# Two combining stages: the resident rows are added by TensorE with the identity instead of by GpSimd

## What was changed

`combine` loses its GpSimd program. TensorE adds the resident row to the bias in PSUM: a product of the identity with the tile opens the accumulation, and the product of gates and `b2` closes it. VectorE's second operation writes the result straight to the resident rows. The intermediate `total` shrinks from 25 tiles to 5, so VectorE's first operation also waits for the second of the group before. The column sums wait tile by tile, and the stores for the five tiles of their group.

```diff
@@ -1486,14 +1486,14 @@
 
 def combine(nc, name, r, q, experts, b2, out):
 
-    names = "b2_in gates_turned gatesT_kept bias_ready first second joined summed meaned out_stored" + "".join(f" y_in{g}" for g in range(NG))
+    names = "b2_in gates_turned gatesT_kept bias_ready first second summed meaned out_stored" + "".join(f" y_in{g}" for g in range(NG))
     E = experts
     with phase(nc, name, names) as k:
         s, sb = k.s, k.sb
         y_in = [s[f"y_in{g}"] for g in range(NG)]
         b2s = sb("b2", [E, D])
         y = sb("y", [T, NT, 2 * D])
-        total = sb("total", [T, NT, D])
+        total = sb("total", [T, U, D])
         gatesT = sb("gatesT", [E, U, T])
         turned = [k.banks[u // 4][0:E, (u % 4) * T:(u % 4 + 1) * T] for u in range(U)]
         bias = [k.banks[2 + u][0:T, 0:D] for u in range(U)]
@@ -1509,20 +1509,12 @@
                         sp.dma_start(y[p0:p1, U * g:U * (g + 1), :], pair_rows[g][p0:p1]).then_inc(y_in[g], 16)
                 if out is not None:
                     for g in range(NG):
-                        sp.wait_ge(s["joined"], g + 1)
+                        sp.wait_ge(s["second"], U * (g + 1))
                         for p0, p1 in ((0, SPLIT), (SPLIT, T)):
                             sp.dma_start(rows_of(out, g)[p0:p1], home[p0:p1, U * g:U * (g + 1), :]).then_inc(s["out_stored"], 16)
                     sp.wait_ge(s["out_stored"], 32 * NG)
                 sp.wait_ge(s["b2_in"], 16)
 
-            @block.gpsimd
-            def _(pool):
-                for g in range(NG):
-                    at = slice(U * g, U * (g + 1))
-                    pool.wait_ge(s["second"], U * (g + 1))
-                    nc.gpsimd.tensor_tensor(home[:, at, :], home[:, at, :], total[:, at, :], ALU.add).then_inc(s["joined"], 1)
-                pool.wait_ge(s["joined"], NG)
-
             @block.vector
             def _(dve):
                 for g in range(NG):
@@ -1530,13 +1522,16 @@
                     for u in range(U):
                         i = U * g + u
                         dve.wait_ge(s["bias_ready"], i + 1)
-                        nc.vector.scalar_tensor_tensor(total[:, i, :], y[:, i, 0:D], q.gates[:, i, 0:1], bias[u],
+                        if g > 0:
+                            dve.wait_ge(s["second"], U * (g - 1) + u + 1)
+                        nc.vector.scalar_tensor_tensor(total[:, u, :], y[:, i, 0:D], q.gates[:, i, 0:1], bias[u],
                                                        ALU.mult, ALU.add).then_inc(s["first"], 1)
                     for u in range(U):
                         i = U * g + u
                         dve.wait_ge(s["first"], i + 1)
-                        nc.vector.scalar_tensor_tensor(total[:, i, :], y[:, i, D:2 * D], q.gates[:, i, 1:2], total[:, i, :],
+                        nc.vector.scalar_tensor_tensor(home[:, i, :], y[:, i, D:2 * D], q.gates[:, i, 1:2], total[:, u, :],
                                                        ALU.mult, ALU.add).then_inc(s["second"], 1)
+                dve.wait_ge(s["second"], NT)
                 if out is None:
                     dve.wait_ge(s["summed"], 1)
                     nc.vector.tensor_scalar(q.mean[:], sums, 1.0 / N, None, ALU.mult).then_inc(s["meaned"], 1)
@@ -1554,8 +1549,8 @@
             @block.tensor
             def _(pe):
                 def sum_group(g):
-                    pe.wait_ge(s["joined"], g + 1)
-                    for u in range(U):
+                    for u in range(U):
+                        pe.wait_ge(s["second"], U * g + u + 1)
                         nc.tensor.matmul(sums, r.ones[:], r.nodes[:, U * g + u, :], start=False, stop=False)
 
                 pe.wait_ge(s["b2_in"], 16)
@@ -1570,7 +1565,8 @@
                         pe.wait_ge(s["gatesT_kept"], U * g + u + 1)
                         if g > 0:
                             pe.wait_ge(s["first"], U * (g - 1) + u + 1)
-                        nc.tensor.matmul(bias[u], gatesT[:, u, :], b2s[:], start=True, stop=True).then_inc(s["bias_ready"], 1)
+                        nc.tensor.matmul(bias[u], r.ident[0:T, 0:T], home[:, U * g + u, :], start=True, stop=False)
+                        nc.tensor.matmul(bias[u], gatesT[:, u, :], b2s[:], start=False, stop=True).then_inc(s["bias_ready"], 1)
                     if out is None and g > 0:
                         sum_group(g - 1)
                 if out is None:
```

## The program it belongs to

```python
# graph layer: x is the graph convolution, core its expert layer
core = zeros(N, D).at[tok_s].add(g_s[:, None] * (h2 + b2))   # two experts per row
y = x + core
mean = jnp.mean(y, axis=0)
var = jnp.mean((y - mean) ** 2, axis=0)
return (y - mean) * jax.lax.rsqrt(var + BN_EPS) * gamma + beta
...
# dense layer: cw holds two gates per row
h = gelu(xf @ w1 + bb1)
acc = acc + we[:, None] * (h @ w2 + bb2)
...
x = x + dense_layer(layernorm(x))
```

## Baseline

| what | before |
|---|---|
| median of 3 runs | 1651.88 us (1649.49 to 1655.81) |
| the profiled execution's own time | 1655.61 us |
| its span | 1653.6 us |
| TensorE matmuls busy | 1336.9 us (81%) |
| VectorE busy | 584.1 us (35%) |
| GpSimd busy | 739.7 us (45%) |
| mean granted TensorE clock, as a share of full speed | 0.794 |

### Its profile

The page is one execution under the profiler, slowest core; times in us unless marked ns, Lnnn a source line. Parts: engine busy times, 40 slices in busy tenths (PEclk is TensorE's granted clock), DMA queues, the critical chain, the costliest instruction groups (busy, mean ns, idle before and its releaser), DMA issues. The chain is left out here.

```text
span 1653.6 us, 26296 instructions
## 1 busy us (share of the span) xinstructions
PE 1336.9 (81%) x7655; PEld 1144.4 (69%) x7655; DVE 584.1 (35%) x1737; ACT 309.0 (19%) x820; POOL 739.7 (45%) x729
## 2 busy tenths in 40 slices
PE   3967988589796978888726999999967645999986
PEld 3755778568585776767714998999955534888874
DVE  5542433412213131311483333333335663221214
ACT  2500010020211102020302332333311312122111
POOL 2064443257666666750022555555523012555543
PEclk9956665579596978878556999999977656999995
DMA  3232127123323332320204888887744113666658
GB/s 101 87 102 67 52 73 235 33 70 106 92 87 93 89 97 83 105 74 17 78 0 151 262 260 279 294 261 250 250 125 97 47 31 96 207 207 215 209 161 232
DMA packets 141724, 222.23 MB, mean 134 GB/s; under 512 B 18410, under 2 KB 90502, under 8 KB 141659
## 3 DMA queue, kind: packets, MB, share of 16 engines
q1 hardware_dynamic: 108779, 137.10, 26.6%
q0 software_dynamic: 32880, 84.30, 17.3%
HBM read 189.32 MB, written 37.55 MB: 137 GB/s over the span
## 5 line engine op out<-in xcount | busy, mean ns | idle before, releaser
L589 POOL DMA_INDIRECT graph_rows<-scaled_nodes,src_idx x391 | 385.2, 985 | 351.0 <-DVEq L702 160.8
L940 PE MATMUL graph_psum<-graph_hot,graph_rows 128*128 128x64 f32 x1568 | 247.9, 338 | 45.5 <-DVE graph_hot L690 44.8
L940 PEld LDWEIGHTS graph_psum<-graph_hot,graph_rows 128*128 128x128 f32 x1568 | 245.3, 252 | 50.6 <-issue 50.6
L1463 PE MATMUL graph_experts_psum<-graph_experts_xT,graph_experts_w1s 128*128 128x128 f32 x1360 | 168.4, 278 | 4.2 <-DMA graph_experts_w1s<-in_gnn_w 3.9
L1463 PEld LDWEIGHTS graph_experts_psum<-graph_experts_xT,graph_experts_w1s 128*128 128x128 f32 x1360 | 160.4, 194 | 6.2 <-DVE graph_experts_xT L1381 3.6
L1473 PE MATMUL graph_experts_psum<-graph_experts_w2s,graph_experts_hidden 128*128 128x256 f32 x672 | 159.0, 380 | 0.5 <-ACT graph_experts_hidden L1431 0.5
L698 DVE TENSOR_TENSOR accT<-accT,graph_psum 128x128 f32 x98 | 28.3, 289 | 364.4 <-PE graph_psum L940 354.7
L1355 POOL DMA_INDIRECT graph_pairs<-graph_experts_y,graph_experts_y_idx x84 | 85.5, 1018 | 125.6 <-DVE graph_experts_x_idx L1385 91.2
L1431 ACT ACTIVATE graph_experts_hidden<-graph_experts_psum,graph_experts_b1T 128x128 f32<-128x128 f32 x340 | 96.9, 368 | 222.3 <-PE graph_experts_psum L1463 221.9
L1473 PEld LDWEIGHTS graph_experts_psum<-graph_experts_w2s,graph_experts_hidden 128*128 128x128 f32 x672 | 121.3, 191 | 13.6 <-issue 0.6
L1347 POOL DMA_INDIRECT graph_experts_x<-graph_tokens,graph_experts_x_idx x90 | 91.0, 1011 | 58.3 <-DVE graph_experts_x_idx L1385 32.1
(11 more groups left out here) (461 smaller groups left out, 1630.9 us busy)
## 6 DMA issues: line engine op xcount, KB each, us to landing
graph_experts_w1s<-in_gnn_w SPq DMA_DIRECT2D x64, 512.0 KB, 4.6
graph_experts_w2s<-in_gnn_w SPq DMA_DIRECT2D x64, 512.0 KB, 5.1
dense_experts_w1s<-in_ffn_W SPq DMA_DIRECT2D x29, 512.0 KB
dense_experts_w2s<-in_ffn_W SPq DMA_DIRECT2D x29, 512.0 KB, 3.9
graph_rows<-scaled_nodes,src_idx POOLq DMA_INDIRECT x391, 2.8
graph_pairs<-graph_blank SPq DMA_DIRECT2D x1, 5600.0 KB
graph_combine_y<-graph_pairs SPq DMA_DIRECT2D x5, 1120.0 KB
dense_combine_y<-dense_pairs SPq DMA_DIRECT2D x5, 1120.0 KB
```

The source lines that it names most:

```text
L589: nc.gpsimd.indirect_dma_start(out=rows[:, GC * n + c, :], out_offset=None, in_=a.h_dram[:, :], in_offset=bass.IndirectOffsetOnAxis(ap=a.s ...
L940: done = nc.tensor.matmul(seg[n][:, c * W:(c + 1) * W], rows[:, GC * (g % RING) + e, c * 128:(c + 1) * 128], hot[n][:, e, :], start=e == 0 ...
L1463: done = nc.tensor.matmul(up_ps[v][:, j * W * B:(j + 1) * W * B], w1s[:, n, c, j * 128:(j + 1) * 128], xT[:, v, c, :], start=c == 0, stop= ...
```

## Timing with the edit

New time over old: 1.0302, so slower.

| what | before | after |
|---|---|---|
| median | 1653.51 us (4 runs, 1649.49 to 1655.81) | 1702.07 us (4 runs, 1699.02 to 1708.71) |
| ratio, 95% interval | | 1.0302 (1.0264 to 1.034) |
| span of the profiled execution | 1653.6 us | 1700.0 us |
| graph stage: issue of the load of `b2` to the column mean | 1228.61 to 1273.74, 45.1 us | 1224.72 to 1288.88, 64.2 us |
| dense stage: issue of the load of `b2` to the end of the span | 1611.32 to 1653.6, 42.3 us | 1626.14 to 1700.0, 73.9 us |

The changed kernel is 3% slower. The two stages grew by 19.0 and 31.6 us. From the column mean to the dense stage the two traces take the same, 337.6 and 337.3 us; ahead of the graph stage the later trace happens to be 3.9 us shorter, and so the spans differ by 46.4 us.

What follows compares the result with a forecast made beforehand. The prediction took TensorE at a granted clock of 0.50 to set the pace in the dense stage. It added 20 us there and 3 us in the graph stage: 1651.9 + 20 + 3 = 1675 us, range 1653 to 1683.

Steps and rivals of the forecast that it cites:

- The dense stage grows by 20 us: Dense combining stage: added identity passes cost 23.2 us on TensorE at clock 0.50, less GpSimd's last addition of 2.88 us.
- the cost of the added passes: Dense stage: ten identity passes per group cost like the bias passes, 4.64 us, so 5 x 4.64 = 23.2 us.
- The graph stage grows by 3 us: Graph combining stage: identity passes add about 12 us, against 4.5 us saved at the end and 4 us absorbed early.
- The 4 us that early groups were to absorb: Graph stage: early groups wait for y, so 4 us of the added identity passes would be absorbed there.
- The saving at the end: Graph stage, behind the last bias pass: GpSimd's 2.88 us goes and sums start tile by tile, saving 4.5 us.
- The other side: Dense stage: 125-row identity passes raise the clock, 5.9 us a group, near 1650 us; chances 0.25 within 0.5%, 0.05 faster.

## Afterwards

### Why the prediction was wrong

The prediction said 1675 us, slower by 23 us, with 1683 us as its upper end. It was to come from two steps, 20 us in the dense stage and 3 us in the graph stage. The direction was right; the measured 1702.07 us lies outside the range, as the loss is twice as large (48.6 us).

**The main cause.** The change puts an identity product of 125 rows in front of each bias product, which has only 8 rows in the dense stage and 64 in the graph stage. In turns, each product costs 1.14 us at half clock, as the next weight load doesn't start until the product before it ends (0.65 us of idle weight load each time), and the clock stays at half speed through the whole dense stage. Five dense groups so take 13.0 us each instead of 6.1. With zero rows added to make all products 125 rows, in the same order and with the same adds on TensorE, the kernel took 1651.17 us: a product then takes 0.85 us at half clock, and 0.43 us once the clock has risen, as it does within the first group of either stage.

**"The dense stage grows by 20 us": mechanism right, size wrong.** It was forecast that TensorE sets the pace there, that the clock stays at 0.50, that the loads of `y` hide nothing and that GpSimd's last 2.88 us go. All four held. The step that failed is the cost of the added passes, taken as that of the bias passes, ten in 4.64 us. The twenty take 11.5 us, not 9.3: the bias products became dearer too, from 0.93 to 1.14 us. The difference, five times 6.86 us, is 34.3 us; less 2.88, 31.4 us, beside the 31.6 us that the stage grew. The price could be seen in the kernel before, where the five turns of the gates, with 125 rows, follow the bias passes of the group before, with 8:

```profile
1618.90 0.72 PEld L1568 LDWEIGHTS dense_combine_psum<-ident,dense_logits 125*8 125x8 f32 x5 [0.66 <-issue]
```

The weight load is idle for 0.66 us at this one passage from 8 to 125 rows in each group; in the changed kernel a group has ten such idle times.

**"The graph stage grows by 3 us": wrong.** It grew by 19.0 us. The estimate let the identity passes run at 2.42 us for ten, with only the first group at half clock. The clock stayed at 0.50 through two groups, until the first column sums ran; in the kernel before it did so as well, but those groups were half as long. The third group's products start 33.95 us after the load of `b2` was issued instead of 21.6 us: 12.3 us of the loss. The 4 us that early groups were to absorb while they wait for `y` didn't exist either. Of these lines of the kernel before, the first shows the only wait of TensorE in the first two groups that hangs on `y`, 0.99 us, and the second the start of the third group's products:

```profile
1244.36 4.63 PE L1559 MATMUL graph_combine_psum<-nodes,ones 125*125 125x256 f32 x10 [0.99 <-POOL nodes L1523]
...
1250.22 2.42 PE L1573 MATMUL graph_combine_psum<-graph_combine_b,graph_combine_gatesT 64*125 64x256 f32 x10 [0.36 <-ACT graph_combine_gatesT L1552]
```

The rest of the growth, 6.7 us, comes behind that point, where the products take 0.62 us each instead of the 0.48 of the estimate: for three groups of ten this difference is 4.2 us. The saving at the end held: from the last bias pass to the column mean it is 4.8 us instead of 9.8, where 4.5 us less was estimated. The terms of this estimate also make more than the 3 us stated: 12 less 4.5 and 4 is 3.5 us, and a first group at half clock, 4.62 instead of 2.42 us for ten passes, makes it 5.7.

**The other side.** The prediction named a rise of the clock in the dense stage as the way in which the time could end near 1650 us. In the kernel as changed it didn't come. It is real all the same: with the five identity products of a group issued in one piece the clock of the dense stage rose and fell in each group and the kernel took 1655.77 us; with 125 rows throughout it stayed up and the kernel took 1651.17 us. What was missing in the argument is that the order of the same products decides about it.

**What the rivals were worth.** With the products skewed so that neighbours in time never wrote the same PSUM bank, a product next to one of another row count still took 1.14 us, and two of the same row count in sequence took 2.07 us together. With the identity products of a group in one piece each took 0.93 us. So neither the bank nor the identity is what makes a product longer.

The Trainium skill says on its page TensorEngine Tiling (Array Packing), under Tiling Modes, that "Changing tiling mode (not just tile) drains the TensorE", and it gives row modes of 128, 64 and 32 rows. This case's trace agrees in kind: 0.65 us of idle weight load at each change between 125 rows and 8 or 64 at half clock, and none between products of 125 rows. That the products of 8 and 64 rows run in such a mode is no reading of the profile, and no run here shows it by itself.

How the loss divides between the held-back loads and the clock can only be given per product: from 1.14 to 0.85 us by equal rows, from 0.85 to 0.43 us by the clock. No run has the one without the other for a whole stage. What makes the chip raise the clock was not isolated: in the skewed order, where products of both row counts still took turns, it was at full speed for some 4 us of the dense stage.

### What to carry to other kernels

Before adding products to TensorE, look at the row counts of their neighbours: products of different row counts in turns can cost more than both kinds in runs. Here the kernel took 1702 us with them in turns, 1656 us in runs, and 1651 us with the small operand padded with zero rows. Look also at the granted clock of the stretch, not at TensorE's busy share alone: 11.75 of 12 us busy at half clock looked like a full engine. And price an added step at its place in the sequence: a duration read from a run of like instructions is not that of one between unlike ones.

### What was unexpected of the hardware

- A busy TensorE at half clock for the whole dense stage: 65 us from 1628 to 1693, busy for all but the 0.3 us per group in which it waits for the copied gates, at 0.50. With zero rows added, which are no more than padding for the result, the clock rose within the first group.
- The clock rises and falls within one group of 7 to 8 us: 0.99 from 1618 to 1621, 0.50 from 1621 to 1624, 0.94 from 1624 to 1627, where five products of 125 rows and five of 8 rows take turns in runs.
- Additions on TensorE can be as cheap as the prediction's other side had it (near 1650 us): with 125 rows on both sides, the kernel with the change took 1651.17 us (ratio 0.9976 to the kernel before as it was) and the kernel before 1654.64 us (ratio 1.0002). In the changed kernel with zero rows the ten products of a dense group take 4.4 us at full clock, and the loads of `y` end last.
